# Centring and scaling the keys of a tile by two instructions over sixteen heads

**Profile.** The page is one execution under the profiler, slowest core; times in us unless marked ns, Lnnn a source line. Parts: engine busy times, 40 slices in busy tenths (PEclk is TensorE's granted clock), DMA queues, the critical chain, the costliest instruction groups (busy, mean ns, idle before and its releaser), DMA issues. The chain is left out here.

```text
span 2745.2 us, 52838 instructions
## 1 busy us (share of the span) xinstructions
PE 2229.8 (81%) x14997; PEld 1419.5 (52%) x15077; DVE 2001.7 (73%) x5929; ACT 1302.7 (47%) x2700; POOL 775.9 (28%) x1295
## 2 busy tenths in 40 slices
PE   3899999999999999999744399999999999832591
PEld 2777778778778778777622123322322223231360
DVE  4877777777777777777577598888888888375135
ACT  1555455555545545545412126666666666700350
POOL 3445454454444444444401400000000000002204
PEclk9999999999999999999866569999999999955795
DMA  3000000000000000000101231211212210030112
GB/s 111 7 12 11 9 6 11 11 5 11 11 5 11 11 5 11 11 5 11 34 23 34 60 46 19 33 21 23 31 19 29 26 19 1 3 140 15 43 44 66
DMA packets 96032, 68.79 MB, mean 25 GB/s; under 512 B 50752, under 2 KB 83008, under 8 KB 95296
## 3 DMA queue, kind: packets, MB, share of 16 engines
q1 hardware_dynamic: 88272, 60.82, 10.6%
q0 software_dynamic: 2048, 4.20, 0.5%
q10 hardware_dynamic: 5616, 2.56, 0.3%
HBM read 50.20 MB, written 16.94 MB: 24 GB/s over the span
## 5 line engine op out<-in xcount | busy, mean ns | idle before, releaser
L1461 DVE TENSOR_REDUCE cmax<-ps_q 128x1 f32<-128x512 f32 x1024 | 641.0, 682 | 94.6 <-PE ps_q L1350 92.5
L1315 ACT ACTIVATE pT<-ps_t 128x1024 f32<-128x1024 f32 x512 | 496.3, 1021 | 334.4 <-PE ps_t L1366 329.9
L460 ACT ACTIVATE pr<-ps_s,nmax 128x320 f32<-128x320 f32 x512 | 265.2, 523 | 498.3 <-DVE nmax L742 497.5
L1350 PE MATMUL ps_q<-ka,qa 96*128 96x512 bf16 x1024 | 378.3, 400 | 50.4 <-DMA ka<-parts_dram 31.8
L335 PE MATMUL ps_s<-KT,qT 128*128 (+1 forms) x2048 | 330.6, 290 | 0.0
L335 PEld LDWEIGHTS ps_s<-KT,qT 128*128 128x128 f32 x2048 | 304.7, 205 | 18.6 <-issue 10.6
L1366 PE MATMUL ps_t<-qa,ka 128*128 128x512 bf16 x945 | 288.3, 381 | 9.2 <-DMA qa<-mT 5.4
L1377 PE MATMUL ps_o<-pT,vg 128*32 128x512 f32 x2048 | 272.8, 605 | 0.4 <-ACT pT L1315 0.4
L567 POOL TENSOR_SCALAR pr<-pr,prec 128x320 f32<-128x320 f32 x512 | 270.5, 540 | 0.0
L1350 PEld LDWEIGHTS ps_q<-ka,qa 96*128 96x128 bf16 x1024 | 85.1, 97 | 358.5 <-DVE cmax L1461 267.6
L742 DVE TENSOR_REDUCE nmax<-ps_s 128x2 f32<-128x640 f32 x256 | 208.4, 814 | 66.8 <-PE ps_s L344 66.4
(11 more groups left out here) (248 smaller groups left out, 3470.3 us busy)
## 6 DMA issues: line engine op xcount, KB each, us to landing
qa<-parts_dram SPq DMA_DIRECT2D x144, 64.0 KB
ka<-parts_dram SPq DMA_DIRECT2D x144, 64.0 KB
gV<-gk_dram SPq DMA_DIRECT2D x66, 128.0 KB, 2.9
parts_dram<-part SPq DMA_DIRECT2D x16, 384.0 KB, 2.8
w<-in_w SPq DMA_DIRECT2D x2, 2048.0 KB, 10.3
xg<-xs_dram SPq DMA_DIRECT2D x40, 64.0 KB, 1.8
xs_dram<-zeros SPq DMA_DIRECT2D x39, 64.0 KB, 2.1
ys_dram<-yo ACTq DMA_DIRECT2D x39, 64.0 KB, 1.6
```

Source lines behind the costliest of these rows:

```text
L460: e = act.activation(pr[:, p % 2, a * KEYS:(a + 1) * KEYS], ps_s[p % 2][:, a, 0:KEYS], ACT.Exp, bias=nmax[:, p % 2, a:a + 1], scale=1.0, a ...
L1315: act.activation(pT[:, step % 2, 2 * k:2 * k + 2, :], ps_t[k][:, :, :], ACT.Exp, scale=SCALE1).then_inc(t_exp, 1)
L1350: pe.matmul(ps_q[bank(s, (kind, c))][:, :], qa[0:FULL, hg, a, k * P:(k + 1) * P], ka[0:FULL, hg, a, h * 512:(h + 1) * 512], start=True, st ...
L1461: dve.tensor_reduce(cmax[:, a, k, h:h + 1], ps_q[bank(s, (kind, c))][:, :], AX.X, ALU.max, negate=True).then_inc(unit_read, 1)
```

**Starting point.**

- time, median of three runs: 2749.15 us (2748.05 to 2756.35)
- profiled execution, its own time: 2747.04 us
- its span: 2745.2 us
- PE, DVE, ACT, POOL busy in the span: 81%, 73%, 47%, 28%
- mean granted clock of PE: 0.892
- 400 to 1100 us (about 17 tiles of the first attention), PE, DVE, ACT, POOL busy: 647.48, 532.14, 363.90, 333.33 us

**Task.**

```python
def _layernorm(x, g, b):
    m = jnp.mean(x, axis=-1, keepdims=True)
    v = jnp.var(x, axis=-1, keepdims=True)
    return (x - m) * jax.lax.rsqrt(v + EPS) * g + b
...
kv = _apply_rotary(kv, emb)
...
lkv = _look_around(kv.reshape(bh, windows, W, DH), -1.0)
lkv = _layernorm(lkv, ln_local_g, ln_local_b)
lsim = jnp.einsum('bwid,bwjd->bwij', lq, lkv)
```

**Patch.** A new tile `dif` holds the centred keys. `normalise` is called once for each tile of tokens, in step 4, for all sixteen heads: one subtraction and one multiplication of 128 x 1024 elements, with the column of means and the column of scales spread along each head's 64 elements, take the place of sixteen instructions of 128 x 64 that do both at once. The multiplication waits for the subtraction. Step 5 keeps `add_bias(n, 0)` alone. `cen_done` counts once for each tile.

```diff
+    dif = sb("dif", [P, H0, DH])
...
-    DVE_STEPS = 35
+    DVE_STEPS = 36
...
         def gain(n, half):
-            pool.wait_ge(cen_done, 2 * n + half + 1)
+            pool.wait_ge(cen_done, n + 1)
...
-        def normalise(n, half, own, mark):
+        def normalise(n, own, mark):
             own.wait(mark)
             if not is_first(n):
                 dve.wait_ge(vn_done, 2 * n)
-            for h in range(8 * half, 8 * half + 8):
-                c = dve.tensor_scalar(cen[:, h, :], kvr[:, h, :], sm[:, 2, h:h + 1], sm[:, 7, h:h + 1],
-                                      ALU.subtract, ALU.mult)
-            c.then_inc(cen_done, 1)
+            own.wait(own.done(dve.tensor_tensor(dif[:, :, :], kvr[:, :, :],
+                                                sm[:, 2, :].unsqueeze(2).to_broadcast([P, H0, DH]), ALU.subtract)))
+            dve.tensor_tensor(cen[:, :, :], dif[:, :, :], sm[:, 7, :].unsqueeze(2).to_broadcast([P, H0, DH]),
+                              ALU.mult).then_inc(cen_done, 1)
...
-                    elif p in (4, 5):
-                        normalise(n, p - 4, own, mark)
-                        if p == 5:
-                            add_bias(n, 0)
+                    elif p == 4:
+                        normalise(n, own, mark)
+                    elif p == 5:
+                        add_bias(n, 0)
```

More of the change, by code:

```diff
@@ L765, in _ @@
         seg_shift(0, own)
-        normalise(0, 0, own, mark)
-        normalise(0, 1, own, mark)
+        normalise(0, own, mark)
         seg_probs(0, own)
```

**Predicted.** The prediction took TensorE as the busiest engine in the first attention, 647 of 700 us. From 2749 us it took 41 us for the wait and about 40 us for the clock, giving 2668 us, range 2632 to 2712 us.

**Outcome.** The edit saved 2.4% of the run time.

| | before | after |
|---|---|---|
| time, median | 2750.38 us | 2684.99 us |
| ratio, 95% interval | | 0.9759 [0.9743, 0.9776] |
| span of the profiled execution | 2745.2 us | 2684.4 us |
| first to last of the 256 maxima of the first attention (start to start) | 60.6 to 1351.2 us | 57.8 to 1286.2 us |
| mean granted clock, 400 to 1100 us | 0.93 | 0.98 |

The kernel is 65 us faster. The stretch of the first attention fell from 1290.6 to 1228.4 us, by 62.2 us, and the span by 60.8 us: what was gained was gained there.

What follows compares the result with a forecast made beforehand.

Steps and rivals of the forecast that it cites:

- The main cause: Step 5 loses VectorE's 2.37 us ahead of the first bias addition, so biased keys are ready some 2 us sooner.
- The two large instructions: On VectorE in step 4, each takes 1.21 to 1.37 us, 2.4 to 2.8 us together; step 4 hardly changes.
- The clock: Behind the turn of the keys, TensorE's clock stays up in most tiles: 1 to 1.5 us a tile, 32 to 48 us.
- The wait itself: In step 6 TensorE's wait for the biased keys, 1.3 us a tile, goes: 41 us over 32 tiles.
- VectorE counts only where TensorE waits for it: In the first attention, TensorE is busiest, so VectorE changes count only at its wait in step 6, 1.27 us.
- new waits for VectorE in step 7: Some of the gain will meet these waits in step 7; no separate size given.
- a gain forecast at 81 us: In the first attention, 41 us from the removed wait for biased keys plus about 40 us from the clock.
- The way to the other side: Large instructions beside GpSimd's division take 2 us more; TensorE waits about 0.5 us a tile more; near 2765 us; slower 0.06.

**Why the prediction held in its range, with two steps wrong inside.**

**The main cause, right in kind.** The forecast was that VectorE loses 2.4 us of step 5, that TensorE then waits no longer for the biased keys, and that the time falls. With eight such instructions put back in step 5 (and the loop's code in the same place) the kernel took 2759.03 us against 2642.17 us (they took 3.38 us there and not 2.37 us, so the 117 us are somewhat too much); with the same eight spread over three places where VectorE sat idle it took 2648.66 us. That is the main cause of the 65 us: eight instructions no longer stand in step 5, ahead of the bias and of the maxima of step 6. It is neither the amount of VectorE's work nor the form of the two large instructions.

**The two large instructions, right.** They were put at 2.4 to 2.8 us together, hardly more than the eight small ones of step 4. They took 1.225 and 1.241 us.

**The clock, right.** It was forecast to stay up in most tiles without the wait, for 32 to 48 us. The mean granted clock of 400 to 1100 us rose from 0.93 to 0.98, and the falls that are left lie at the start of VectorE's loop and not behind the turn of the keys. In the kernel before with the wait only filled by unused transposes it was 1.00, and that kernel ran 41 us faster (ratio 0.9853 [0.9836, 0.9869]).

**The wait itself, too small.** It was put at 1.3 us a tile, 41 us in all. With the loop's code in its old place the changed kernel has the ratio 0.9617 [0.9593, 0.9641], 103 us; less the 41 us of the clock some 62 us are left, 1.9 us a tile, if the two simply add. The step that failed was to hold that VectorE counts only where TensorE waits for it, once a tile, and to read the price from that one wait. The eight instructions also held up the maxima of step 6, and behind them the segment weights and, by way of ScalarE's exponentials, its copy `oT` of the attention's output, for both of which TensorE waits. Where the kernel before only had the bias set ahead of them, the wait for the keys went, but over 18 tiles TensorE waited 20.9 us for the segment weights and 26.3 us for `oT`, 2.6 us a tile, and the gain was 47 us, about that of the clock. (Of the two waits for `oT` in a tile, the one in step 6, 0.60 us in one tile, does not hang on the eight, which have only begun by then; the later one, 1.00 us there, stands behind the late maxima.) With the eight away from both, and the clock at 1.00 as well, it waited 3.1 us for `oT` and 15.1 us for GpSimd over 19 tiles, 1.0 us a tile. The difference of 1.7 us a tile is an estimated 53 us over 32 tiles, most of the 59.0 us by which the stretch of the first attention is shorter. TensorE also waited for VectorE in step 5 already, for the logits, 13.0 us from 400 to 1100 us (the rows name ScalarE, but the code of that turn has no wait for ScalarE); the change left those 13.0 us as they were.

**The loss at the loop's start, not foreseen.** The forecast put what is given back down to new waits for VectorE in step 7. There are none to speak of. About 39 us were given back elsewhere: VectorE stood still for some 3 us at the start of every second tile (42.7 us in 14 waits), TensorE waited 26.3 us for it there, its clock fell at 7 of the 9 starts from 400 to 1100 us, and the queue for code loaded 113 packets, not 43. With 44 tiny fills ahead of the loop, as many instructions as the change had taken out there, the idle time went, the packets were 43 again, and the ratio fell from 0.9759 to 0.9617. "Runtime: NRT & Kernel Launch" of the Trainium skill, under "Instruction fetch mechanics", says that a taken branch whose target is not in the engine's current window of code must wait for a load; the idle time and the packets agree with it. Exactly where the loop lay against such a window was not measured.

So a gain forecast at 81 us was 103 us, less 39 us that the forecast did not have: the two errors lie on opposite sides, and that 2685 us came out near 2668 us is partly luck.

**The way to the other side, half right.** It was that the large instructions and GpSimd's division get in each other's way. They do: the division of step 4 takes 2.07 us and not 1.04 us, and TensorE waits 0.79 us a tile for it. But it is GpSimd that stands still and not VectorE, whose two instructions keep their 1.2 us each, and little or no time is lost by it: with one operand of the large instructions read from PSUM the division took 1.04 us again, TensorE waited for ScalarE instead, and the kernel took 2648.61 us against 2642.17 us with GpSimd held up. That run has an added copy of 0.20 us a tile on VectorE, so it does not show the loss to be exactly nothing.

**What to carry to other kernels.**

Where an instruction in an engine's program holds up several results, look at what stands behind the first wait before pricing its removal: moving one result past it may only pass the wait to the next, and removing it may give more than the wait that is seen. Idle time with no cause at the start of a loop, together with more packets in the code queue, pointed here to a loop whose code is loaded anew in each turn; a change that shortened the program brought it about, and a few instructions ahead of the loop showed it. And a wait that goes with a fall of the clock has two prices; unused work in the gap separated them here.

**What the runs showed of the hardware that was not expected.**

- The same loop of VectorE began each turn without idle time of its own, or with some 3 us of it, by 44 instructions of place ahead of it.
- The two large elementwise instructions of VectorE, with both operands in SBUF, held GpSimd up: an instruction of 128 x 1 took 1.19 us and not 0.19 us beside the first large one, a division 2.07 us and not 1.04 us beside the second; with one operand in PSUM both were as fast as beside the eight small instructions of step 4 before (0.19 and 1.04 us). "SBUF — State Buffer" of the Trainium skill, under "Who interferes with whom", says that VectorE with two SBUF inputs contends with a GpSimd instruction that reads SBUF; the trace agrees.
- The time that TensorE waits does not by itself tell its clock. In the kernel with the bias set ahead TensorE waited 1.2 us a tile for the segment weights and 26.3 us over 400 to 1100 us for `oT`, and the clock was 1.00; in the kernel before, with 22.3 us for the keys and 12.5 us for `oT`, it was 0.93. At one start of the loop in the changed kernel TensorE waited 1.78 us and the clock stayed at 1.00, while at 7 of 9 it fell.
